# Down weights dequantised once under gate/up, spilled to device memory as bf16, and loaded for each token half

**Profile.** How to read it: one execution, slowest core, us unless ns; L and a number is a source line. 1 busy time by engine, 2 the same in 40 slices (tenths; PEclk the granted TensorE clock), 3 DMA queues, 4 the chain that set the end, 5 groups by cost and what they waited for, 6 DMA issues and landing times.

```text
span 5455.5 us, 66685 instructions; the slowest of 8 cores (5436.4 to 5455.5 us)
## 1 busy us (share of the span) xinstructions
PE 5148.7 (94%) x24528; PEld 2349.9 (43%) x24528; DVE 3615.6 (66%) x4248; ACT 697.2 (13%) x2095; POOL 688.1 (13%) x674
## 2 busy tenths in 40 slices
PE   6999999999998999999999999999999999889895
PEld 2444544544443444444444444444444444334332
DVE  1335764762227666666666666666679999999997
ACT  2323552540000000000000000000000000000000
POOL 1000000014430000000000000000002222222233
PEclk9999999999999999999999999999999999999997
DMA  9553324367673111111011111111122222433234
GB/s 165 81 91 69 75 45 76 67 150 179 158 170 112 35 35 35 35 35 34 31 34 35 46 57 40 35 35 35 35 93 89 69 79 78 151 97 98 90 102 134
DMA packets 189534, 424.45 MB, mean 78 GB/s; under 512 B 36096, under 2 KB 85120, under 8 KB 182816
## 3 DMA queue, kind: packets, MB, share of 16 engines
q1 hardware_dynamic: 150912, 281.51, 15.6%
q0 software_dynamic: 38304, 138.69, 14.9%
HBM read 480.08 MB, written 78.71 MB: 102 GB/s over the span
## 4 chain that ended last, share of the span: by engine, by line
PE 65%; DVE 23%; DMA 4%; issue 4%; another core or an unknown queue 2%; ACT 1%; SPq 0%; DVEq 0%; POOL 0%; ACTq 0%; POOLq 0%
PE ps L529 42%; PE ps L318 12%; DVE wd L930 7%; DVE wd L936 7%; PE ps L501 6%; DVE wd L943 6%; DMA ring<-wqkv 2%; DMA ly<-y_sp 1%; DMA xr<-x_res 1%; PE ps L552 1%; DVE Y L991 1%; PE ps L402 0%; PE ps L312 0%; DVE y2h L972 0%
## 5 line engine op out<-in xcount | busy, mean ns | idle before, releaser
L529 PE MATMUL ps<-x1T,ws 128*128 128x512 bf16 x11008 | 2380.8, 379 | 5.0 <-DVE x1T L879 5.0
L529 PEld LDWEIGHTS ps<-x1T,ws 128*128 128x128 bf16 x11008 | 1077.7, 98 | 1308.8 <-issue 12.7
L552 PE MATMUL ps<-hbX,wd 128*128 128x512 bf16 x3264 | 737.6, 385 | 71.1 <-DVE wd L943 70.9
L855 DVE TENSOR_TENSOR ws<-ws,ss 128x2048 bf16<-128x2048 int16 x344 | 765.8, 2286 | 8.9 <-DVE ws L846 0.5
L318 PE MATMUL ps<-ring,xt 128*128 128x512 bf16 x3072 | 683.7, 381 | 7.5 <-DMA ring<-wqkv 7.3
L552 PE MATMUL ps<-hbR,wd 128*128 128x512 bf16 x2240 | 497.1, 381 | 50.2 <-DVE wd L943 50.2
L552 PEld LDWEIGHTS ps<-hbX,wd 128*128 128x128 bf16 x3264 | 321.0, 99 | 475.0 <-issue 106.0
L501 PE MATMUL ps<-oT,slab 128*128 128x512 bf16 x2048 | 450.9, 383 | 21.2 <-DVE Y L891 21.1
L837 DVE TENSOR_SCALAR ws<-pk 128x2112 int16<-128x2112 int16 x344 | 223.8, 711 | 370.7 <-DMA pk<-pk_t 370.7
L318 PEld LDWEIGHTS ps<-ring,xt 128*128 128x128 bf16 x3072 | 298.9, 98 | 366.8 <-issue 29.1
L914 DVE TENSOR_TENSOR hst<-ps,SG 128x512 bf16<-128x512 f32 x172 | 118.1, 687 | 502.8 <-PE ps L529 502.8
(11 more groups left out here) (129 smaller groups left out, 2770.2 us busy)
## 6 DMA issues: line engine op xcount, KB each, us to landing
ring<-wqkv POOLq DMA_DIRECT2D x128, 512.0 KB, 15.9
dpk<-dpk_t SPq DMA_DIRECT2D x64, 744.0 KB, 5.4
pk<-pk_t SPq DMA_DIRECT2D x86, 528.0 KB, 3.8
slab<-wo_t POOLq DMA_DIRECT2D x38, 1024.0 KB, 9.6
y_sp<-Y SPq DMA_DIRECT2D x122, 256.0 KB, 2.5
ly<-y_sp SPq DMA_DIRECT2D x96, 256.0 KB, 3.3
h_sp<-hst SPq DMA_DIRECT2D x172, 128.0 KB, 1.7
xr<-x_res SPq DMA_DIRECT2D x64, 256.0 KB, 6.0
```

The costliest lines, as they stand in the source:

```text
L529: mm = t.matmul(bank(b + mat), ws[f % 4][:, mat * 33 + kt, :], x1T[half][:, kt, :], start=(kt == 0), stop=(kt == 31))
L552: mm = t.matmul(bank((k + 2) % 6), wd[k % 2][:, kt, :], hb_at(half, kt, kt + 1)[:, 0, :], start=(kt == 0), stop=(kt == NF - 1))
L855: ins = v.tensor_tensor(out=ws[b][:, j0:j0 + 16, :], in0=w16[:, j0:j0 + 16, :], in1=ss[z][:, m, :].unsqueeze(1).broadcast_to([128, 16, 128 ...
```

**Starting point.**

| what | before |
|---|---|
| median of 3 timed runs | 5558.64 us (5510.23 to 5731.31) |
| the profiled execution, own time | 5457.15 us |
| its span, slowest core (all cores) | 5455.5 us (5436.4 to 5455.5) |
| TensorE matmuls, busy | 5148.7 us, 94% of the span |
| VectorE, busy | 3615.6 us, 66% |
| granted TensorE clock, mean of the cores | 0.980 to 0.983 |
| gate/up, from 3000 to 3500 us: TensorE, VectorE busy | 500.00 us, 311.16 us |
| down, from 4300 to 4500 us: TensorE, VectorE busy | 186.62 us, 197.23 us |
| bytes moved by DMA | 424.45 MB, mean 78 GB/s |

**Computes.**

```python
def _dequantize(qweight, scales, qzeros, group_size=GROUP_SIZE):
    iw = _unpack_int4(qweight)
    iz = _unpack_int4(qzeros)
    zeros = jnp.repeat(iz, group_size, axis=0)
    scale = jnp.repeat(scales, group_size, axis=0)
    return (iw - zeros).astype(scales.dtype) * scale
...
gate = x2 @ w_gate                 # [tokens, 4096] @ [4096, 11008]
up = x2 @ w_up
h = jax.nn.silu(gate) * up
out = h @ w_down                   # [tokens, 11008] @ [11008, 4096]
...
x = _layernorm(x + _L0_attn_ref(x, ...), axis=-1)
x = _layernorm(x + _L0_ffn_ref(x, ...), axis=-1)
```

**Change tried.** Each down tile is dequantised once, by VectorE during gate/up (between the two `h_mult` of 32 of the gate/up tiles, 4 to 78), into a staging buffer `wst`, and stored as bf16 in device memory (`wd_sp`, 32 x 2752 KB). In the down stage each of the 64 steps loads its tile from there into `wd`, two steps ahead, once the buffer's matmuls are done. For gate/up, `dq(f + 4)` now follows the products of tile f, whose buffer it takes, so that up to three tiles stand ready; before, `dq(f + 1)` came ahead of the `h_mult` of tile f. In the diff the loops over k in 0 to 63 are, in order, those of TensorE, VectorE and SyncE in the down stage. The loads of the first three pieces of h, which went out at gate/up tiles 50 to 56, go out at tiles 81 to 83, since `wst` lies in their place.

```diff
+def down_tile_at(f):
+    k = -(-(f - 4) * 5 // 12)
+    return k if 4 <= f and k < 32 and 4 + k * 12 // 5 == f else None
...
+    wd_sp = dint("wd_sp", [32, 128, NF, 128], BF16)
...
-    wd = [sb("wd0", [128, 93, 128], BF16, R2 + 33792), sb("wd1", [128, 93, 128], BF16, R2)]
-    dpk = [sb("dpk0", [128, 93, 16], I32, R2 + 59136), sb("dpk1", [128, 93, 16], I32, RG)]
+    wd = [sb("wd0", [128, NF, 128], BF16, R2 + 33792), sb("wd1", [128, NF, 128], BF16, R2)]
+    wst = sb("wst", [128, 93, 128], BF16, RG + 17408)
+    dpk = [sb("dpk0", [128, 93, 16], I32, R2 + 59136), sb("dpk1", [128, 93, 16], I32, RG + 41216)]
...
         for k in range(64):
-            t.wait_ge(dv_wd, k + 1)
+            t.wait_ge(d_wd[k % 2], 16 * (k // 2 + 1))
...
         def dq_down(k):
-            w16 = wd[b][:].bitcast(I16)
+            w16 = wst[:].bitcast(I16)
...
-                v.wait_ge(pe_dn, k - 1)
+                v.wait_ge(d_wst, 16 * k)
...
         for f in range(3, NF):
-            g = f + 1
-            if g < NF:
-                for p in range(10):
-                    dq(g, p)
-            h_mult(UO[f, 0])
-            if f == NF - 1:
-                dq_down(0)
-            h_mult(UO[f, 1])
+            h_mult(UO[f, 0])
+            if down_tile_at(f) is not None:
+                dq_down(down_tile_at(f))
+            h_mult(UO[f, 1])
+            if f + 4 < NF:
+                for p in range(10):
+                    dq(f + 4, p)
...
         for k in range(64):
-            if k + 1 < 64:
-                dq_down(k + 1)
...
+        def wd_load(k):
+            if k >= 2:
+                y.wait_ge(pe_dn, k - 1)
+            y.dma_start(out=wd[k % 2][:], in_=wd_sp[k % 32]).then_inc(d_wd[k % 2], 16)
...
         for f in range(3, NF):
+            h_store(UO[f, 0])
+            k = down_tile_at(f)
+            if k is not None:
+                y.wait_ge(dv_wd, k + 1)
+                y.dma_start(out=wd_sp[k], in_=wst[:, 0:NF, :]).then_inc(d_wst, 16)
+                if k + 2 < 32:
+                    dpk_load(k + 2)
+            h_store(UO[f, 1])
+            if f + 5 < NF:
+                pk_load(f + 5)
+            if f in (81, 82, 83):
+                if f == 81:
+                    y.wait_ge(d_wst, 16 * 32)
+                    h_stored(UO[f - 1, 1])
+                hb_load(0, f - 81)
+            if f == 83:
+                y.wait_ge(dv_pk, NF)
+                y.wait_ge(dv_ws, NF)
+                y.wait_ge(pe_gu, 2 * UO[82, 1] + 2)
+                wd_load(0)
...
         y.wait_ge(pe_gu, 2 * len(GU))
+        wd_load(1)
         hb_load(0, 5)
         hb_load(0, 6)
...
             y.wait_ge(dv_y2, k + 1)
+            if k + 2 < 64:
+                wd_load(k + 2)
```

More of the change, by code:

```diff
@@ L270, in build_program @@
     d_x1 = [sem("d_x10"), sem("d_x11")]
+    d_wst, d_wd = sem("d_wst"), [sem("d_wd0"), sem("d_wd1")]
     d_y2st = [sem("d_y2st0"), sem("d_y2st1")]
@@ L919, in dq_down @@
             b = k % 2
-            w16 = wd[b][:].bitcast(I16)
+            w16 = wst[:].bitcast(I16)
             v.wait_ge(d_dpk[b], 16 * (k // 2 + 1))
             if k == 0:
[L923 to L926, removed]
+                v.wait_ge(pe_ln, 2)
+                v.wait_ge(dv_ln, 64)
             else:
-                v.wait_ge(pe_dn, k - 1)
+                v.wait_ge(d_wst, 16 * k)
             for p in range(4):
@@ L942, in dq_down @@
             for s, (k0, k1) in enumerate(SEG):
-                ins = v.tensor_tensor(out=wd[b][:, k0:k1, :], in0=w16[:, k0:k1, :],
+                ins = v.tensor_tensor(out=wst[:, k0:k1, :], in0=w16[:, k0:k1, :],
                                       in1=dss[b][:, s, :].unsqueeze(1).broadcast_to([128, k1 - k0, 128]),
@@ L955, in dve_program @@
             dq(3, p)
-        for u in range(2, 6):
+        h_mult(2)
+        for u in range(3, 6):
             h_mult(u)
+            for p in range(10):
+                dq(u + 1, p)
         for f in range(3, NF):
-            if f > 3 and f + 1 < NF + 1:
-                pass
-            g = f + 1
-            if g < NF:
-                for p in range(10):
-                    dq(g, p)
-            h_mult(UO[f, 0])
-            if f == NF - 1:
-                dq_down(0)
-            h_mult(UO[f, 1])
+            h_mult(UO[f, 0])
[3 more added lines that the diff above has]
+            if f + 4 < NF:
+                for p in range(10):
+                    dq(f + 4, p)
         def ln2_sub(dst, n, inc=True):
@@ L1278, in scales @@
                 g.wait_ge(dv_wd, k - 1)
-            g.dma_start(out=dss[k % 2][:], in_=dss_t[k % 32]).then_inc(d_dss[k % 2], 16)
+            g.dma_start(out=dss[k % 2][:], in_=dss_t[k]).then_inc(d_dss[k % 2], 16)
         def residual(k):
@@ L1289, in residual @@
             g.tensor_tensor(out=X1[b][:], in0=X1[b][:], in1=rstd[half][:], op=ALU.mult).then_inc(po_x1, 1)
-        scales(0)
-        scales(1)
+        for k in range(32):
+            scales(k)
         residual(0)
@@ L1310, in pool_program @@
                 g.tensor_tensor(out=acc2_q[:], in0=acc2_q[:], in1=sq2[:], op=ALU.add).then_inc(po_acc2, 1)
-            if k + 2 < 64:
-                scales(k + 2)
         g.wait_ge(ac_rstd, 4)
@@ L1426, in dpk_load @@
                 y.wait_ge(dv_dpk, k - 1)
-            y.dma_start(out=dpk[k % 2][:], in_=dpk_t[k % 32]).then_inc(d_dpk[k % 2], 16)
+            y.dma_start(out=dpk[k % 2][:], in_=dpk_t[k]).then_inc(d_dpk[k % 2], 16)
+        def wd_load(k):
+            if k >= 2:
+                y.wait_ge(pe_dn, k - 1)
+            y.dma_start(out=wd[k % 2][:], in_=wd_sp[k % 32]).then_inc(d_wd[k % 2], 16)
         def x1_load(k):
@@ L1436, in sp_program @@
             h_store(u)
[L1437 to L1451, removed]
+        pk_load(4)
+        pk_load(5)
+        y.wait_ge(pe_ln, 2)
+        y.wait_ge(po_acc, 64)
+        dpk_load(0)
+        dpk_load(1)
+        for u in range(3, 6):
+            h_store(u)
+            if u > 3:
+                pk_load(u + 2)
+        for f in range(3, NF):
+            h_store(UO[f, 0])
[18 more added lines that the diff above has]
+                wd_load(0)
             if f == NF - 2:
-                y.wait_ge(pe_gu, 2 * UO[83, 1] + 2)
-                dpk_load(1)
                 h_stored(UO[NF - 2, 1])
@@ L1471, in sp_program @@
         for k in range(64):
-            if k + 2 < 64:
-                dpk_load(k + 2)
             if k == 4:
```

**Effect.** Change in run time: -2.5%.

The change makes the kernel 2.5% faster: ratio 0.9747, 95% interval 0.9701 to 0.9792 (5324.62 us at best, against 5457.69 us for the kernel before). The median over all six executions is nevertheless 5853.44 us (5644.98 us over six of the kernel before), because in four of the six, the profiled one too, the cores of one die ran at a granted clock of 0.83 to 0.89 and took 5843 to 6204 us, as happens to the kernel before too (up to 6209 us); such executions are left out of every comparison here.

A forecast was written before the change was run, and what follows sets the result against it. The prediction took VectorE's dequantising to set the down stage's pace and TensorE gate/up's. Saving 148 us less 20 us of stalls gave 128 us off 5457, about 5330; median put at 5390 us, 8 in 10 between 5310 and 5480.

The forecast's parts named there:

- 148 us go, 20 us come back in stalls, 128 us remain: Down stage: dropping dequantising leaves 1187 us of matmuls, saving 148 us; less 20 us of stalls, 128 us off 5457.
- The bare matmuls: Down stage: 5504 matmuls at 215.7 ns each need 1187 us once all dequantising is removed.
- The 20 us: Down stage: 20 us subtracted for stalls where loads of h share the queue, at its start and between token halves.
- the sum: Whole kernel: 148 - 20 = 128 us off the profiled 5457, about 5330 us.
- 618 us of dequantising fit under gate/up: Gate/up: 618 us moved into VectorE's 770 us idle over 74 tiles, some 95% load, gate/up unchanged.
- Three tiles of lead absorb each 19 us burst: Gate/up: three tiles dequantised ahead absorb each 19 us burst of down-tile work on VectorE, so gate/up stays unchanged.
- A weight tile needs 14.1 us in the steady state: Down stage: each 2752 KB tile load takes 14.1 us, within the 18.6 us allowed.
- The way to a slower kernel: Down stage: with eight cores streaming, tiles land in 23 us, stage 1472 us, median about 5700; slower by over 2%: 0.08.
- The failing step: Whole kernel: from executions of 5457 to 5731 us, median put between the sum and old median less the gain, 5390 us.

**Why the gain came as forecast and the time did not.**

**The main cause of the gain: TensorE no longer waits for VectorE in the down stage.** Before, VectorE dequantised every down tile in 19.3 us and had other work as well, the matmuls of a tile took 18.6 us, and TensorE waited 63 times, 121.1 us in all. After, those waits are gone and the stage fell from 1334.7 to 1209.0 us, 125.7 of the 136.2 us by which the span of the same core shrank: TensorE's idle time in the stage went from 114.6 to 12.7 us, and its busy time for the same matmuls from 1220.1 to 1196.3 us. When only a third of the dequantising was taken away from the kernel before (the zero-point subtraction, 6.45 us a tile), with no spill and no other change, the stage fell to 1205.9 us and the time to 5323.09 us (one execution): it was the amount of VectorE's work per tile, and not the buffers or the traffic of VectorE beside the matmuls.

**148 us go, 20 us come back in stalls, 128 us remain: right.** Of the forecast 128 us the stage gave 125.7. The 148 us were the stage less its bare matmuls; the waits inside it were 114.4 of them (the 121.1 us hold one of 6.7 us that lies ahead of the stage's first matmul), and the rest, a longer busy time of TensorE for the same matmuls, the prediction did not name. The bare matmuls had been put at 1187 us (5504 at 215.7 ns), and the stage took 1209.0, so 22 us are stalls and slower clock, where 20 were subtracted. The 20 us had no working behind them, so that their size came out is luck; the place was right, at the stage's start (one wait of 4.3 us for h) and between the token halves. Between the halves the loads of h stand in one queue with the weight tiles, the DMA moves 285 to 383 GB/s, and TensorE waits and then runs at a mean granted clock of 0.82 to 0.84 in windows of 10 us, between its levels of 1.2 and 2.4 GHz. With the reloads of the weight tiles left out the stage took 1195.9 us and the clock stayed at 1.00 there. The six pieces of h that cross between the halves are 73 x 128 KB = 9.6 MB. The first goes out at 4631.1 us, when the first half's last step begins to free its place; the 2.8 MB weight tile that is needed after the next step goes out behind them, at 4647.9 us, and lands 29.5 us later. From the first piece to that landing 46 us pass, where the matmuls of the two steps take 37 us, so TensorE waits. The Trainium skill (HBM Reference, section Specifications (TRN2)) gives about 358 GB/s per core when both cores of a pair stream. The trace agrees: the three windows with the DMA full, 338, 383 and 364 GB/s, have a mean of 362 GB/s; no run here shows a core streaming alone.

**Not in the sum: 6.9 us at the stage's entry.** Before, 7.1 us passed between the last matmul of gate/up and the first of the down stage, since TensorE waited 6.7 us for VectorE to finish the first tile. With the first tile loaded, 0.2 us pass.

**618 us of dequantising fit under gate/up, which stays unchanged: right, though VectorE's load was put too high.** Gate/up took 2399.5 us against 2399.0. VectorE was busy for 453.07 of 500 us, 91%, not some 95%; the prediction's own figures, 618 us on top of 62% of 2043 us, come to 92%.

**Three tiles of lead absorb each 19 us burst (the dequantising of a down tile in a gate/up tile): true of the kernel, but not needed.** The longer lead alone, in the kernel before, changed nothing (ratio 1.000, interval 0.9987 to 1.0013). The changed kernel with one tile of lead, its packed weights loaded a tile earlier, ran in 0.975 of the time before (0.9726 to 0.9773) and its gate/up in 2402.4 us. A tile with a burst takes VectorE 36.8 us against 27.7 us of matmuls; the next without one wins back 10 us, so one tile ahead covers the 9 us that are missing. That three tiles must stand ready was not worked out in the prediction.

**A weight tile needs 14.1 us in the steady state: right as a bound.** The median was 10.1 us; one of the 64 took 29.5 us, behind the h of the second half, and the others at most 12.1 us. The way to a slower kernel, every tile landing in 23 us, did not come about; the 23 us were worked out from no row, and no run shows them.

**Where the prediction failed: the level of the median.** It put the median at 5390 us, between 5310 and 5480; it was 5853.44 us. The failing step is the last one: "Executions of the kernel before spread from 5457 to 5731 us, so I put the median between the sum and the old median less the gain". It took the three times of before for a sample whose middle stays put. Further executions of that same kernel reached 6209 us, and four of the six of the changed kernel took 5843 to 6204 us at a granted clock of 0.83 to 0.89 on one die, so that the median tells of that clock and not of the change. On core 6 of the profiled execution the clock was 1.00 from 2000 to 2500 us and 0.81 from 3000 to 3500 us, where 500 us held 1867 matmuls instead of the 2319 of core 1. What lowers it stays open; no run shows that the change does, since 6 of 10 executions of the kernel before with only the longer lead in gate/up had it too. The sum before that step, "about 5330 us", is what the other two measured, at 0.98 to 0.99: 5324.62 and 5329.15 us.

**What to carry to other kernels.**

A stage whose slower engine needs 19.3 us against 18.6 us looks balanced, yet with the other work on that engine the stage took 148 us more than its bare matmuls in 64 steps: read a window of the steady state (197 of 200 us busy on VectorE, 187 on TensorE) rather than the span's averages. Work that two passes repeat can be done once where that engine has slack, and the price is a transfer that must land within one step of the other engine, 10.1 us of 18.6 here; look for its cost where other large loads stand in the same queue. Once TensorE sets the pace, taking more from VectorE buys nothing: a third less work in place (the zero points left out) came to 5323 us, as much as moving all of it.

**What the runs showed of the hardware that was not expected.**

A wait costs more than its idle time. In the down stage TensorE's idle time fell from 114.6 to 12.7 us, by 101.9 us, and the stage by 125.7: the busy time of the same matmuls fell too, by 23.8 us, at a median of 379 ns in both. One matmul takes 379 ns from start to end but follows the one before it after 215.7 ns in a full stream, so one that is followed by a wait shows 163 ns that nothing overlaps: an estimate of 10 us for 62 waits. Most of the rest is the clock. These are windows of the kernel before, and at the end one of the changed kernel:

```profile
4130.00:4690.00 560.00, 521.96 (x2399) 232.61 (x2398) 552.35 (x532) 17.64 (x28) 154.27 (x138) 1.00 0.27 78
4820.00:5300.00 480.00, 432.99 (x1944) 191.06 (x1945) 471.40 (x472) 14.49 (x23) 134.94 (x115) 0.98 0.33 98
4926.60:4930.80 4.20, 4.20 (x12) 1.53 (x13) 4.09 (x5) 0.63 (x1) 2.91 (x3) 0.60 0.65 212
4820.00:5250.00 430.00, 430.00 (x1994) 194.97 (x1993) 45.59 (x69) 14.52 (x23) 121.00 (x92) 1.00 0.57 205
```

In the first window, in the first token half, a matmul kept TensorE busy for 217.6 ns at a clock of 1.00; in the second, in the second half, for 222.7 ns at 0.98. Over its 1944 matmuls that is an estimate of 10 us. The third window follows a wait of 2.63 us for VectorE: its matmuls run for the most part at the lower level, 1.2 GHz. After other waits of 2.60 us, such as that before 4905.3 us, the clock stayed at 1.00, so the wait before it does not settle it alone.

VectorE's activity does not slow the matmuls: beside a VectorE busy for 143.23 of 200 us, with the subtraction left out of the kernel before, TensorE fitted in 928 matmuls, and beside one busy for 7.60 us, in the changed kernel, also 928.

GpSimd's issue of a load of scales for a down tile took 597 ns in the median before and 2650 ns after, under gate/up, and these loads landed in 12.1 instead of 5.0 us. All 30 of the long issues, each 2.65 us, begin 0.02 to 0.03 us after VectorE begins the unpackings of the next gate/up tile (four `TENSOR_SCALAR` from `pk` to `ws`, 2.56 us together) and end just after them. Before, at 4327.40 us, an issue took 0.60 us beside the unpacking of a down tile, so a busy VectorE alone does not stretch it. The store of the 2752 KB tile has been issued 0.5 us earlier, and no run parts the two. It cost nothing, since nothing waited for it.
